# The last stage of an attention kernel: the steps' order, joined sums, a second exponent buffer, and reciprocals by logarithm and exponential

## The diff under test

The last unit's sums are placed ahead of every max score: three max scores are placed ahead instead of nine, and they stand behind the sums. The MLP's pieces stand at steps 4, 8, 11 and 14 on TensorE instead of 9, 11, 15 and 19, and on ScalarE they all stand ahead of the first exponential. The first exponential scores come at step 12 instead of 20: three, then five more from step 14, and from the ninth on they are 13 steps behind as before. The two halves of a part's sums are joined, except in the last part, and odd parts write their exponentials to other buffers. The division's reciprocal moves from VectorE to ScalarE, as a logarithm and an exponential. GpSimd issues the low parts of the first left operand one unit later.

```diff
+        e3_odd = [qx[:, n // 2, n % 2].rearrange("p h n -> p (h n)") for n in range(4)]
+        e3_odd += [byq[:, n] for n in range(2)] + [byk[:, n] for n in range(2)]
...
-        FIRST, LAG = 20, 13
+        LAG = 13
-        ROWS_AT, VALUES_AT = 10, 12
-        SUMS_LAG, COPY_AT, FINISH_AT = 3, 11, 14
+        ROWS_AT = [8, 17] + [BLOCKS * u + 10 for u in range(2, PARTS)]
+        VALUES_AT = [10] + [2 * BLOCKS * i + 12 for i in range(1, IMGS)]
+        SUMS_AT, COPY_AT, FINISH_AT = 10, 11, 14
+        LAST_SUMS = (SCORES - 2, SCORES + 2)
-        AHEAD = 9
-        CENTRE_AT, VARY_AT, EXPAND_AT, CONTRACT_AT = 9, 11, 15, 19
-        NORM_AT, MLP_AT = 14, 20
-        THIRD_BANK_AT = 24
+        AHEAD = 3
+        CENTRE_AT, VARY_AT, EXPAND_AT, CONTRACT_AT = 4, 8, 11, 14
+        NORM_AT, MLP_AT = 10, 14
+        THIRD_BANK_AT = 18
+        FIRST, AGAIN = 12, 14
         def started(step):
-            return min(max(2 * (step - FIRST), 0), max(step - LAG, 0))
+            early = min(2 * max(step - FIRST, 0), 3) + min(2 * max(step - AGAIN, 0), BLOCKS - 3)
+            return max(early, step - LAG)
+        def exponents(e):
+            return e3_odd[e % BLOCKS] if e // BLOCKS % 2 else e3[:, e % BLOCKS, :]
...
# TensorE, by exponential e
-                        if (q := one_of(e - SUMS_LAG - QUEUED + 1, QUEUED, 2 * PARTS)) is not None:
-                            sums(q // 2, q % 2)
+                        if (u := one_of(e - SUMS_AT, BLOCKS, PARTS - 1)) is not None:
+                            sums(u, 0)
+                            sums(u, 1)
+                        if e in LAST_SUMS:
+                            sums(PARTS - 1, LAST_SUMS.index(e))
...
# VectorE
-                nc.vector.reciprocal(rcp[:, u % 2, at:at + P // 2], nd2[:, u % 2, P + at:P + at + P // 2])\
-                    .then_inc(n_rcp, 1)
-                nc.vector.reciprocal(rcp[:, u % 2, :], pden).then_inc(n_rcp, 1)
...
# ScalarE
-                nc.scalar.activation(nd2[:, u % 2, :], ps[:, 0, 0:2 * P], ACT.Copy).then_inc(n_nd, 1)
+                op = nc.scalar.activation(lden[:, 0:P], pden, ACT.Ln)
+                nc.scalar.activation(nd2[:, u % 2, :], pnum, ACT.Copy).then_inc(n_nd, 1)
+            def invert_result(u):
+                nc.scalar.activation(rcp[:, u % 2, :], lden[:, 0:P], ACT.Exp, scale=-1.0).then_inc(n_rcp, 1)
-                        after(act, n_pv, e // QUEUED - 1)
+                        after(act, n_pv, 2 * (e // BLOCKS) - 2)
+                        nc.scalar.activation(exponents(e), exp_bank(e), ACT.Exp).then_inc(n_exp, 1)
...
# GpSimd, between the attention's last units
-                    direct_rows(pool, 0, LEFT, n_left[0])
+                    direct_rows(pool, 0, LEFT, n_left[0], (0,))
                 elif u == TOTAL - 1:
+                    direct_rows(pool, 0, LEFT, n_left[0], (1,))
...
# TensorE, the last attention unit
                 exp_scores(u)
                 project(u - 1)
-                ahead(0, 1)
                 sums(u)
-                ahead(2, 3, 4, 5, 6)
+                for m in range(AHEAD):
+                    nl_max(m)
                 project(u)
-                ahead(7)
-                nl_rows(0)
-                ahead(8)
```

More of the change, by code:

```diff
@@ L209, in build @@
         ys = sb("ys", [P, 2, HALF])
-        nd2 = sb("nd2", [P, 2, 2 * P])
+        nd2 = sb("nd2", [P, 2, P])
         rcp = sb("rcp", [P, 2, P])
@@ L1336, in sums @@
                     nb = QUEUED * q + s
-                    mm = nc.tensor.matmul(py[C * s:C * s + C, :], gv[:, u // 2 % 2, nb, :], e3[:, nb, :],
+                    mm = nc.tensor.matmul(py[C * s:C * s + C, :], gv[:, u // 2 % 2, nb, :], exponents(BLOCKS * u + nb),
                                           start=(q == 0), stop=(q == 1))
@@ L1360, in rest @@
                         variances_last(pe)
+                        max_rows(0)
                     elif step == EXPAND_AT:
@@ L1372, in rest @@
                             exp_scores(e)
-                        if (q := one_of(e - SUMS_LAG - QUEUED + 1, QUEUED, 2 * PARTS)) is not None:
-                            sums(q // 2, q % 2)
+                        if (u := one_of(e - SUMS_AT, BLOCKS, PARTS - 1)) is not None:
[3 more added lines that the diff above has]
+                            sums(PARTS - 1, LAST_SUMS.index(e))
                         if (u := one_of(e - FINISH_AT, BLOCKS, PARTS)) is not None:
                             finish(u)
[L1377 to L1382, removed]
+                    if step in ROWS_AT[1:]:
+                        max_rows(ROWS_AT.index(step))
+                    if step in VALUES_AT:
+                        values(VALUES_AT.index(step))
+            return max_scores, rest
         def add_tokens(engine, u):
@@ L1410, in maxima @@
                                             negate=True).then_inc(n_m8, 1)
[L1412 to L1417, removed]
-                nc.vector.reciprocal(rcp[:, u % 2, at:at + P // 2], nd2[:, u % 2, P + at:P + at + P // 2])\
-                    .then_inc(n_rcp, 1)
             def finish_last(u):
-                dve.wait_ge(n_z, u + 1)
-                after(dve, n_tmp, u - 1)
-                nc.vector.reciprocal(rcp[:, u % 2, :], pden).then_inc(n_rcp, 1)
-                dve.wait_ge(n_rcp, 2 * u + 1)
+                dve.wait_ge(n_rcp, u + 1)
                 dve.wait_ge(n_res, u)
@@ L1441, in rest @@
                         maxima(step)
[L1442 to L1445, removed]
                 finish_last(PARTS - 1)
@@ L1467, in copy_result @@
                 after(act, n_tmp, u - 1)
-                nc.scalar.activation(nd2[:, u % 2, :], ps[:, 0, 0:2 * P], ACT.Copy).then_inc(n_nd, 1)
+                after(act, n_rcp, u)
+                op = nc.scalar.activation(lden[:, 0:P], pden, ACT.Ln)
+                if u == PARTS - 1:
+                    op.then_inc(n_nd, 1)
+                    return
+                nc.scalar.activation(nd2[:, u % 2, :], pnum, ACT.Copy).then_inc(n_nd, 1)
+            def invert_result(u):
+                act.wait_ge(n_nd, u + 1)
+                after(act, n_tmp, u - 1)
+                nc.scalar.activation(rcp[:, u % 2, :], lden[:, 0:P], ACT.Exp, scale=-1.0).then_inc(n_rcp, 1)
             squares_last(act)
             shift_rows(0)
[L1472 to L1480, removed]
+            logs_last(act)
+            reciprocals(act, 4, 1)
+            table(GELU)
+            copy_values(0)
+            for f in range(2):
+                gelu(act, 1, 1, f)
+            table(EXP_AND_LN)
+            for step in range(FIRST, STEPS):
                 for e in due(step):
@@ L1483, in nl_scalar @@
                         act.wait_ge(n_s, e + 1)
-                        after(act, n_pv, e // QUEUED - 1)
-                        nc.scalar.activation(e3[:, e % BLOCKS, :], exp_bank(e), ACT.Exp).then_inc(n_exp, 1)
+                        after(act, n_pv, 2 * (e // BLOCKS) - 2)
+                        nc.scalar.activation(exponents(e), exp_bank(e), ACT.Exp).then_inc(n_exp, 1)
                     if (u := one_of(e - COPY_AT, BLOCKS, PARTS)) is not None:
                         copy_sums(u)
-                    if (u := one_of(e - FINISH_AT, BLOCKS, PARTS - 1)) is not None:
+                    if (u := one_of(e - FINISH_AT, BLOCKS, PARTS)) is not None:
                         copy_result(u)
[L1490 to L1493, removed]
+                    if (u := one_of(e - FINISH_AT - 1, BLOCKS, PARTS)) is not None:
+                        invert_result(u)
+                if step in ROWS_AT[1:]:
+                    shift_rows(ROWS_AT.index(step))
+                if step in VALUES_AT[1:]:
+                    copy_values(VALUES_AT.index(step))
         def nl_pool(pool):
             def finish(u):
-                pool.wait_ge(n_rcp, 2 * u + 2)
+                pool.wait_ge(n_rcp, u + 1)
                 after(pool, n_res, u - 1)
-                nc.gpsimd.tensor_tensor(tmp[:, u % 2, :], nd2[:, u % 2, 0:P], rcp[:, u % 2, :], ALU.mult).then_inc(n_tmp, 1)
+                nc.gpsimd.tensor_tensor(tmp[:, u % 2, :], nd2[:, u % 2, :], rcp[:, u % 2, :], ALU.mult).then_inc(n_tmp, 1)
                 pool.wait_ge(n_tmp, u + 1)
@@ L1512, in build, with direct_rows @@
         RIGHT_SIDE = (rop, ((0, hi4), (1, hi4)), ((2, lo4),))
-        def direct_rows(queue, i, side, loaded):
+        def direct_rows(queue, i, side, loaded, which=(0, 1)):
             h, j = divmod(i, 2)
             dst, high, low = side
-            for arrived, parts in ((n_hi, high), (n_lo, low)):
+            for arrived, parts in [((n_hi, high), (n_lo, low))[part] for part in which]:
                 queue.wait_ge(arrived, h + 1)
@@ L1712, in first_scores @@
                     pe.wait_ge(s_ln[1], 2)
-            nl_max, nl_rows, rest = nl_tensor(pe)
+            nl_max, rest = nl_tensor(pe)
             def last_unit(exp_scores, sums, project):
                 u = TOTAL - 1
-                def ahead(*which):
```

(15 more changed lines are left out.)

## The computation

```python
t = layernorm(tokens(x))                       # 4 images a core, 1024 tokens, 32 channels
for i, shift in enumerate((0, 4)):             # two windowed attention blocks, each with an MLP
    t = _block(t, H, W, shift, ...)            # ends with x + gelu(h2 @ f1w + f1b) @ f2w + f2b
x = image(t)
# last stage: attention of each image over its own 1024 tokens
xf = x.reshape(b, c, n)
g_x = einsum('bcn,oc->bno', xf, Wg) + bg
f = einsum('bnc,bcm->bnm', xf.transpose(0, 2, 1), xf)
y = einsum('bnm,bmo->bno', softmax(f, axis=-1), g_x)
out = einsum('oi,bihw->bohw', Wz, image(y)) + bz + x
```

## Where the time went without the edit

| | us |
|---|---|
| median of three runs | 252.75 (252.15 to 255.18) |
| the profiled execution | 251.93 |
| its span on the core shown, core 2 | 250.1 (247.9 to 250.1 over the cores) |
| TensorE busy, of the span | 215.9 (86%) |
| VectorE, ScalarE, GpSimd busy | 162.9, 168.4, 119.0 |
| TensorE busy 165 to 170, 175 to 180, 200 to 210 | 3.24, 4.33, 10.00 |
| granted clock 160 to 165, 165 to 170, 170 to 175, 190 to 240 | 0.72, 0.84, 0.50, 1.00 |
| one exponential of the last stage (line 1485), mean | 0.599 |
| one maximum of the last stage (line 1402), mean | 0.680 |

### One profiled run, no edit

One profiled execution on the slowest core, in us unless ns is written; L12 is line 12 of the kernel. 1 busy time (PEld: TensorE's weight loads), 2 busy tenths in 40 slices (PEclk: granted clock), 3 DMA queues, 4 the chain that ended last, 5 costly groups with the idle time before them and its releaser, 6 DMA issues. The chain is left out here.

```text
span 250.1 us, 8146 instructions; the slowest of 8 cores (247.9 to 250.1 us)
## 1 busy us (share of the span) xinstructions
PE 215.9 (86%) x3234; PEld 118.0 (47%) x3234; DVE 162.9 (65%) x332; ACT 168.4 (67%) x417; POOL 119.0 (48%) x169
## 2 busy tenths in 40 slices
PE   1799799999999887999887797788899999999881
PEld 1266366665544445534544444343444544545320
DVE  3037969998876678675678486375557578777312
ACT  2345678898897767996767697511448777577770
POOL 4942388878585648464448363913009311110220
PEclk9999899999999999999999999975999999999997
DMA  6543400000001520100020100622104421000000
GB/s 147 148 89 86 142 4 3 3 3 3 4 3 34 139 45 16 32 4 0 3 46 22 26 4 0 159 77 64 42 3 121 100 69 46 25 13 12 11 13 21
DMA packets 7809, 11.14 MB, mean 45 GB/s; under 512 B 1468, under 2 KB 3676, under 8 KB 7772
## 3 DMA queue, kind: packets, MB, share of 16 engines
q1 hardware_dynamic: 6524, 8.26, 13.1%
q0 software_dynamic: 768, 1.57, 2.6%
q10 hardware_dynamic: 480, 0.79, 1.1%
HBM read 3.26 MB, written 1.05 MB: 17 GB/s over the span
## 5 line engine op out<-in xcount | busy, mean ns | idle before, releaser
L1030 POOL TENSOR_TENSOR kbx<-k,cst 64x1024 fp32r<-64x1024 f32 (+1 forms) x32 | 57.0, 1785 | 22.9 <-ACT k L791 19.8
L1402 DVE TENSOR_REDUCE m<-ps 128x1 f32<-128x512 f32 x64 | 41.7, 680 | 22.1 <-PE ps L1281 21.8
L1281 PE MATMUL ps<-rop,lop 128*128 128x512 f32 (+1 forms) x128 | 43.7, 448 | 3.5 <-DMA rop<-cr 1.0
L952 DVE TENSOR_REDUCE mneg<-ps 128x8 f32<-128x512 f32 x64 | 41.3, 685 | 6.5 <-PE ps L635 6.2
L1485 ACT ACTIVATE ex<-ps 128x512 f32<-128x512 f32 x64 | 35.1, 599 | 12.5 <-PE ps L1281 12.3
L806 ACT ACTIVATE ex<-ps 128x512 f32<-128x512 f32 x64 | 33.4, 596 | 2.8 <-PE ps L665 2.7
L1281 PEld LDWEIGHTS ps<-rop,lop 128*128 128x128 f32 (+1 forms) x128 | 22.5, 194 | 24.4 <-issue 7.8
L635 PE MATMUL ps<-kbx,qm 128*128 128x512 f32 x64 | 24.5, 444 | 5.4 <-POOL kbx L1030 1.7
L1042 POOL TENSOR_TENSOR ots<-nd,rden 128x256 f32<-128x256 f32 x16 | 12.0, 748 | 27.5 <-ACT rden L838 26.0
L939 DVE SCALAR_TENSOR_TENSOR qx<-ps,folds,cst 128x512 f32<-128x512 f32 x32 | 22.4, 741 | 0.0
L1499 POOL TENSOR_TENSOR tmp<-nd,rcp 128x128 f32<-128x128 f32 x7 | 3.2, 456 | 40.3 <-DVE rcp L1418 40.3
(11 more groups left out here) (130 smaller groups left out, 338.6 us busy)
## 6 DMA issues: line engine op xcount, KB each, us to landing
kbx<-byr SPq DMA_DIRECT2D x4, 256.0 KB, 3.4
kbx<-bmq SPq DMA_DIRECT2D x4, 256.0 KB, 3.8
kbx<-bmq SPq DMA_DIRECT2D x8, 128.0 KB, 3.7
rop<-hi SPq DMA_DIRECT2D x16, 64.0 KB, 2.0
lop<-hi POOLq DMA_DIRECT2D x16, 64.0 KB, 2.1
xa<-x_dram ACTq DMA_DIRECT2D x4, 128.0 KB, 6.7
byk<-biases_dram SPq DMA_DIRECT2D x4, 128.0 KB, 6.2
rop<-lo SPq DMA_DIRECT2D x8, 64.0 KB, 2.5
```

Of the source, the lines that this page charges most:

```text
L952: nc.vector.tensor_reduce(mneg[:, u % 2, NH * t:NH * t + NH], ps[:, 2 + at % 2, :].rearrange("p (h m) -> p h m", h=NH), AX_X, ALU.max, neg ...
L1030: nc.gpsimd.tensor_tensor(pairs(kbx, b, a)[r, ws], k32[r, b, ws].unsqueeze(2).broadcast_to([64, count, NH, WTOK]), head8[r].unsqueeze(1).u ...
L1281: return nc.tensor.matmul(out, lhs[:, i, nb * P:(nb + 1) * P], rhs[:, i, h * HALF:(h + 1) * HALF], start=True, stop=True)
L1402: nc.vector.tensor_reduce(m16[:, i % 2, nb, half:half + 1], max_bank(m), AX_X, ALU.max).then_inc(n_red, 1)
```

## Forecast, written ahead of the run

The prediction took TensorE to bound the last stage, so the gain had to come from the chain of waits through the last MLP before it. 6.6 - 0.6 - 2.4 + 0.3 = 3.9 us gained gave 248.9 us, range 246.0 to 251.8.

## Measured

Change in run time: +1.1%.

The changed kernel takes 256.19 us (median of 14 runs, 253.61 to 259.05), beside 253.55 us for the kernel before on the same chips. The ratio is 1.0111 with a 95% interval of 1.0075 to 1.0148: slower by 1.1%, where 248.9 us was forecast. Ratios are of undisturbed runs, so they can differ a little from the quotient of two medians.

A forecast was written before the change was run, and what follows sets the result against it.

The forecast's parts named there:

- there the change takes nothing off TensorE: Last stage, once the exponentials run: TensorE sets the time, about 7.1 us a part, and the change saves it nothing.
- The strongest way to a slower kernel: ScalarE, with two extra operations and joined sums, stalls TensorE 0.9 us in each of seven parts: 6.3 us, about 255.2 us.
- The MLP's chain: Stretch before the last stage: fewer steps between the last MLP's links end its second product at about 179.6, 6.6 us earlier.
- The loss while only five exponential scores accompany eight maxima: Steps 14 to 21: VectorE's maxima and MLP residual outlast TensorE's some 3.6 us of work, a loss of 2.4 us.
- two scores fewer made by then: After the MLP: 14 max and 3 exponential scores issued, against 19 and none, giving back 0.6 us.
- The last reciprocal: At the kernel's end: a logarithm and an exponential, about 0.6 us, replace the 0.96 us reciprocal, gaining 0.3 us.

## Afterwards

### Why the prediction was wrong

**The main cause.** The joined sums make the kernel slower, that is, the two halves of a part's sums made one straight after the other (a part is 512 queries of one image). With the sums alone put back into two halves the changed kernel took 250.0 us instead of 256.2, and with joined sums but the maxima's row transposed and copied two steps sooner, so that ScalarE's copy stands ahead of two exponentials, it took 249.6 us. In the kernel before, joined sums alone made it slower by 1.4% (0.9 to 2.0%). Joining leaves TensorE the same matmuls. It takes a 1.07 us piece of TensorE's work, the first half of the next part's sums, out of the 2.2 us in which ScalarE goes from the first exponential after the sums through the copy of the sums and two more exponentials to the copy of the row. The division's matmuls wait for that copy. Before, they never stood idle for it; in the changed kernel they do so six times on every core, 5.9 to 6.0 us in all.

These waits are not lost whole. On the cores that kept the full clock 4.0 us are lost from the first to the last copy of the sums. An estimate from the rows comes out there: of the 5.9 us, 1.1 us come back because TensorE waits less for the row's DMA (0.4 us, from a mean of 1.5 on such cores before), and 0.8 because joined sums take 1.85 us and not twice 0.99 in six parts.

Behind the copy the row travels by DMA, 1.7 us from the copy's end to the score that needs it where nothing else lies between (215.12 to 216.84 in the run with the division later). The Trainium skill's page "DMA: Bandwidth & Descriptors", section "Rules for kernel authors", advises to issue a DMA early, compute, and wait for it late. The runs agree: with the division put behind the wait for the row TensorE stood idle 1.5 us in most parts, its clock fell, and the kernel took 271.4 us; with the row sent sooner it took 249.6 us. How the cost of joining divides between the division's wait and the row's later departure was not measured, as sending the row sooner moves the end of both forward.

**The step that failed: "there the change takes nothing off TensorE", so the steady parts were given no change.** TensorE's work was read rightly (2.27 us for eight scores, as before, and 1.85 us for the sums, from 2 times 0.99). But the sum took work moved within the order as neutral, as long as its amount was the same. The chain of the kernel before was mostly TensorE's alone, and it was not asked which piece of TensorE's work covered which engine's latency. The time from the first to the last copy of the sums grew from 50.1 to 55.1 us on the mean core; with the halves put back it is 50.0.

**The strongest way to a slower kernel was the right place with half the reason.** It said a stall of 0.9 us in each of seven parts through ScalarE, 255.2 us in all, for joined sums and two extra operations. The stall was 0.94 us in the part shown, six times 0.98 on the mean, and the time 256.2 us. The extra operations had no part: with the reciprocals back on VectorE the kernel took 256.0 us with the same six waits. Nor is ScalarE as full as the 6.3 us of each 7.1 us part that were put down for it: with these operations and the sums in halves it is busy 35.4 to 37.5 of 50 us on the eight cores (190 to 240), some 5.2 us in 7.1. The lack of new scores, which joined sums cause on ScalarE, had no part either: with the row's copy sooner ScalarE still idled 1.88 us, and the kernel took 249.6 us. What this step of the prediction lacked is the copy of the maxima's row, for which TensorE waits. The range from 246.0 to 251.8 us left that case out.

**The MLP's chain: the forecast time was met on one core, but the gain was too large.** Its second product was forecast to end at about 179.6, 6.6 us sooner, and ends at 179.7 on the core shown, core 4, which is not the core read before; on that one, core 2, it ends at 180.3. Core 2 was the latest of the eight before. On the mean core the product's last matmul starts at 183.7 before and at 179.9 after, 3.8 us sooner. In the five runs that keep this order and change something behind it, the product starts 4.1 to 5.3 us sooner than in the kernel before. Up to the first copy of the sums, 2.0 us of the 3.8 are left (192.7 to 190.7).

**The loss while only five exponential scores accompany eight maxima: the right kind, a smaller size, and a row on top.** VectorE's maxima were forecast to hold TensorE back by 2.4 us there, and two scores fewer made by then to cost another 0.6. Of these 3.0 us the mean core shows 1.8, the 3.8 us less the 2.0 that are left. In the timeline after, VectorE does run maxima one after another (six in 3.68 us from 181.84), and then both wait for the row of the second part (core 4):

```profile
183.09 0.61 SPq L1542 DMA_DIRECT2D rop<-cr  x1
...
185.12 2.15 PE L1291 MATMUL ps<-rop,lop 128*128 128x512 f32 x5 [0.85 <-DMA rop<-cr]
```

**The gain without the joined sums: about right, in part by luck.** The new order with halves and VectorE's reciprocals (the second exponent buffers stay) gave a ratio of 0.9867, 3.4 us of 254.9, with an interval of 1.5 to 5.3 us. The forecast's terms without the reciprocal, 6.6 - 0.6 - 2.4, are 3.6 us. Both the gain and the losses in that sum were too large, as the two paragraphs above show, and the errors partly cancel: in this run's trace the first copy of the sums comes 2.6 us sooner than before (190.1 against 192.7).

**The last reciprocal: right.** From the logarithm's start to the product's start is 0.65 us (250.38 to 251.03), against 0.99 us with VectorE's reciprocal (245.15 to 246.14): 0.3 us, as forecast. The Trainium skill, in "ScalarE: Activation LUTs", section "Table sets: the hidden batching unit", says that logarithm and exponential lie in one set of tables and need one load between them. The trace agrees: nine table loads in either kernel.

**A part of the loss came through the clock.** From first to last copy, the two cores of the changed kernel that kept a granted clock of 1.00 from 190 to 240 us took 53.5 and 53.7 us, against 49.6 us for the six such cores of the kernel before. The five at 0.97 took 55.0 to 55.3 us, and the one at 0.93, core 4, 57.8 us. So of the mean 5.0 us about 4.0 (53.6 less 49.6) are lost at full clock, and the other 1.0 is the lower clock.

### What to carry to other kernels

Work on the engine that sets the time is not free to move because its amount stays the same: look in the timeline at which wait for another engine each piece covers. Where a wait for a small copy turns up, move the copy ahead in its engine's order first: here two exponentials sooner were worth the whole 6 us, and moving the waiting work later cost 15 us more, by estimate mostly through the lower clock that came with it. Read the gain of a shortened chain from all cores, since one core of one execution can overstate it.

### What the runs showed of the hardware that was not expected

After waits of one to two microseconds TensorE's clock fell to its low level, and not on every core. The changed kernel, core 4, in stretches of two microseconds (TensorE's busy time is the first column after the length, the granted clock the third from the end):

```profile
209.00:211.00 2.00, 1.28 (x18) 0.73 (x19) 0.71 (x2) 1.39 (x5) 0.00 (x0) 1.00 0.23 66
211.00:213.00 2.00, 1.36 (x10) 1.05 (x9) 1.12 (x2) 1.18 (x3) 0.46 (x1) 0.97 0.21 59
213.00:215.00 2.00, 1.46 (x4) 1.19 (x5) 0.30 (x2) 0.60 (x1) 0.60 (x2) 0.50 0.03 7
...
217.00:219.00 2.00, 2.00 (x16) 0.22 (x8) 0.00 (x0) 0.00 (x0) 0.00 (x0) 0.50 0.00 0
```

TensorE had waited 0.95 us for the row's copy and 1.17 us for its DMA, with shorter gaps beside. The clock then stood at 0.50, the 1.2 GHz level, for some six microseconds although TensorE was fully busy from 215 on, and the joined sums took 3.57 us instead of 1.85. From 190 to 240 us it fell once on each of six cores, and not on cores 1 and 3.

Nearly equal waits did not have an equal outcome. Near 234 us core 0 waited 1.27 us for the copy and 0.41 us for the row, and core 1 waited 1.27 and 0.43 us. Core 0's clock then stood at 0.50 from 236 to 239 and its joined sums took 3.25 us; core 1 stayed at 1.00 and took 1.92 us. In the kernel before, the two cores whose longest wait for the row was 1.6 and 1.8 us fell to 0.50 for about three microseconds, and the six with at most 1.3 us kept 1.00 from 190 to 240.

The Trainium skill's page "TensorE: Matmul & The Clock Gate", section "HAM oscillation — how this bites in real kernels", describes a loop that waits for a DMA between bursts of matmuls and falls back to the low clock each time. The waits in that loop are longer than those here. The run with the division later agrees with it in kind: with about 1.5 us of waiting for the row in most parts, the clock fell two to four times on a core from 190 to 240 us, though not in every part, and its mean was 0.80 to 0.88. Why one core falls and another with the same waits does not stays open.
